# New orders of calls on four engines, and twenty filling products of TensorE instead of forty-eight

**Profile.** How to read it: one execution, slowest core, us unless ns; L and a number is a source line. 1 busy time by engine, 2 the same in 40 slices (tenths; PEclk the granted TensorE clock), 3 DMA queues, 4 the chain that set the end, 5 groups by cost and what they waited for, 6 DMA issues and landing times.

```text
span 56.8 us, 1883 instructions; the slowest of 8 cores (54.7 to 56.8 us)
## 1 busy us (share of the span) xinstructions
PE 48.9 (86%) x748; PEld 36.2 (64%) x748; DVE 40.7 (72%) x124; ACT 34.6 (61%) x85; POOL 44.0 (77%) x50
## 2 busy tenths in 40 slices
PE   3998879784789999999999999994994999999920
PEld 3987455531465444858996565673683899999900
DVE  1959986749995677597899668989586759009920
ACT  1722255699998989997041898993643879700000
POOL 6946992997898889989999999699398287994000
PEclk9999999999999999999999999999999999999999
DMA  0674999995008437587069999500000000000033
GB/s 0 159 108 128 296 236 247 304 404 204 0 0 254 102 65 106 60 119 120 22 248 257 231 234 199 114 0 6 12 0 0 12 0 0 0 12 0 0 95 90
DMA packets 5801, 6.31 MB, mean 111 GB/s; under 512 B 2448, under 2 KB 3856, under 8 KB 5792
## 3 DMA queue, kind: packets, MB, share of 16 engines
q1 hardware_dynamic: 5648, 6.08, 43.7%
q10 hardware_dynamic: 144, 0.10, 0.7%
HBM read 5.33 MB, written 0.59 MB: 104 GB/s over the span
## 4 chain that ended last, share of the span: by engine, by line
PE 65%; DMA 14%; ACT 9%; issue 4%; SPq 3%; DVE 1%
DMA stage<-w_in 14%; PE y_ps L1079 9%; PE y_ps L1081 8%; PE y_ps L1080 8%; PE out_ps L1308 7%; PE g_ps L1175 7%; ACT w_hi L531 4%; PE g_ps L1318 3%; PE g_ps L1231 3%; PE g_ps L1220 3%; PE g_ps L1294 3%; ACT elu_r L551 2%; ACT elu_e L547 2%; PE y_ps L1294 2%; PE out_ps L1193 2%
## 5 line engine op out<-in xcount | busy, mean ns | idle before, releaser
L404 POOL TENSOR_TENSOR acc_s<-acc_s,y_tmp 128x384 f32<-128x384 f32 x13 | 13.4, 1035 | 1.2 <-ACT y_tmp L587 0.5
L1079 PE MATMUL y_ps<-w_hi,xt_hi 128*128 128x384 f16 x32 | 10.5, 329 | 1.9 <-POOL w_lo L394 0.9
L587 ACT ACTIVATE y_tmp<-y_ps,rw 128x192 f32<-128x192 f32 x26 | 9.4, 424 | 4.4 <-PE y_ps L1081 4.3
L1080 PE MATMUL y_ps<-w_lo,xt_hi 128*128 128x384 f16 x32 | 10.4, 326 | 0.0
L1081 PE MATMUL y_ps<-w_hi,xt_lo 128*128 128x384 f16 x32 | 10.4, 326 | 0.0
L892 DVE SCALAR_TENSOR_TENSOR acc_v<-y_ps,rw,acc_v 128x192 f32<-128x192 f32 x22 | 8.1, 410 | 1.9 <-PE y_ps L1081 1.8
L437 POOL TENSOR_TENSOR mixed_lo<-mixed,mixed_hi 128x512 f16<-128x512 f32 x6 | 6.9, 1160 | 1.9 <-ACT mixed_hi L612 1.9
L394 POOL TENSOR_TENSOR w_lo<-stage,w_hi 128x768 f16<-128x768 f32 x4 | 6.7, 1690 | 1.7 <-ACT w_hi L531 1.7
L1079 PEld LDWEIGHTS y_ps<-w_hi,xt_hi 128*128 128x128 f16 x32 | 3.1, 97 | 5.9 <-DVE acc_v L888 1.5
L1091 PE MATMUL y_ps<-warm_bf 128*32 128x128 bf16 x48 | 5.2, 297 | 0.9 <-POOL warm_bf L361 0.9
L1091 PEld LDWEIGHTS y_ps<-warm_bf 128*32 128x32 bf16 x48 | 4.6, 137 | 0.9 <-POOL warm_bf L361 0.9
(11 more groups left out here) (167 smaller groups left out, 123.6 us busy)
## 6 DMA issues: line engine op xcount, KB each, us to landing
rw_spread<-rw_rows SPq DMA_DIRECT2D x4, 512.0 KB, 11.3
stage<-w_in SPq DMA_DIRECT2D x4, 384.0 KB, 8.2
out_pack<-out_pack_in SPq DMA_DIRECT2D x1, 722.0 KB, 10.7
v_rows<-v_ones SPq DMA_DIRECT2D x1, 288.0 KB, 2.4
v_blocks<-v_rows SPq DMA_DIRECT2D x4, 72.0 KB
x<-x_in SPq DMA_DIRECT2D x2, 128.0 KB, 2.9
lin_pack<-lin_pack_in SPq DMA_DIRECT2D x1, 256.0 KB, 5.5
q_groups<-q_t SPq DMA_DIRECT2D x4, 64.0 KB, 2.0
```

Source lines behind the costliest of these rows:

```text
L404: g.tensor_tensor(acc_s[:, i, :, :], acc_s[:, i, :, :], y_tmp[:, count % TMP, :, :], ALU.add)\
L587: a_.activation(dst, bank[:, u * W3:(u + 1) * W3], ACT.Copy, scale=rw[:, i, 2 * p + u:2 * p + u + 1]).then_inc(y_read["S"], 1)
L1079: t_.matmul(dst, lh, rh, start=True, stop=False)
L1080: t_.matmul(dst, lh, rl, start=False, stop=False)
```

**Starting point.**

- time, median of 3: 58.4 us (58.36 to 62.38)
- the profiled execution: 58.68 us
- its span on the slowest core (54.7 to 56.8 over the cores): 56.8 us
- PE busy: 48.9 us (86%)
- PEld busy (weight loads): 36.2 us (64%)
- POOL busy: 44.0 us (77%)
- DVE busy: 40.7 us (72%)
- ACT busy: 34.6 us (61%)
- chain that ended last: PE 65%; DMA 14%; ACT 9%; issue 4%; SPq 3%; DVE 1%

**Task.**

```python
xn = layernorm(x)
# attention 1: linear, 16 heads of 8
q, k, v = elu(xn @ Wq + bq) + 1, elu(xn @ Wk + bk) + 1, xn @ Wv + bv
for each token:  s += k v^T; z += k; values = (q s) / (q z + 1e-6)
attn = values @ Wo + bo
# attention 2: projections mixed over 16 experts
logits = normalize(xn) @ normalize(sim) - sigmoid(gates)
rw = softmax(where(mask > 0, relu(logits), -inf))    # two largest where none is positive
q, k, v = (einsum('bte,bted->btd', rw, einsum('btc,ecd->bted', xn, w)) for w in (q_proj, k_proj, v_proj))
a = softmax(causal(q k^T / 8)) @ v
ffn = einsum('bted,edc->btc', a[:, :, None, :] * rw[..., None], o_proj)
out = x + attn + ffn
```

**Modification.** All engines but SyncE get their calls in another order; no call is added or left out but for the filling products: `warm(30)`, `warm(10)` and `warm(8)` become `warm(16)`, nothing and `warm(4)`. A function `fill` is defined and not called.

```diff
--- before.py
+++ after.py
@@ -470,6 +470,7 @@
             w3_low(2)
             w3_low(3)
             y_add(0, 0)
+            eo_low()
             y_add(0, 1)
             y_add(0, 2)
             y_add(0, 3)
@@ -479,22 +480,21 @@
             y_add(1, 2)
             chain_carry(2)
             y_join(1)
-            eo_low()
             y_add(2, 0)
+            y_add(2, 1)
             chain_carry(3)
             qk_low(0)
+            y_add(2, 2)
+            qk_low(1)
+            y_join(2)
             add_carries()
-            y_add(2, 1)
-            qk_low(1)
-            y_add(2, 2)
-            y_join(2)
             y_add(3, 0)
             y_add(3, 1)
+            y_add(3, 2)
             qk_low(2)
-            y_add(3, 2)
             last_sum_s()
+            mixed_low(0, 0)
             qk_low(3)
-            mixed_low(0, 0)
             mixed_low(0, 1)
             mixed_low(1, 0)
             mixed_low(1, 1)
@@ -626,66 +626,66 @@
                               ACT.Copy).then_inc(probs_t_ready, 1)
 
 
+            xt_high(0)
             cast_identities()
-            xt_high(0)
+            xt_high(1)
             lin_high()
-            xt_high(1)
             w3_high(0)
             w3_high(1)
+            gate_exp()
             elu_exp(0)
-            gate_exp()
             elu_relu(0)
             w3_high(2)
+            w3_high(3)
             elu_exp(1)
             elu_relu(1)
-            w3_high(3)
             y_scale(0, 1)
             y_scale(0, 2)
-            keep_weights()
+            eo_high()
             y_scale(0, 4)
             y_scale(0, 5)
+            k_tokens()
+            keep_weights()
             y_scale(0, 7)
-            cast_future()
+            place_k(0)
+            place_k(1)
             y_scale(1, 1)
             y_scale(1, 3)
-            k_tokens()
-            place_k(0)
+            place_k(2)
             y_scale(1, 5)
             y_scale(1, 7)
-            eo_high()
-            place_k(1)
-            place_k(2)
-            qk_high(0)
             y_scale(2, 1)
             y_scale(2, 3)
             y_scale(2, 5)
+            cast_future()
+            y_scale(2, 7)
+            qk_high(0)
+            qk_high(1)
             keep_qk(0)
-            qk_high(1)
-            y_scale(2, 7)
             y_scale(3, 1)
+            y_scale(3, 3)
             soft_exp(0)
-            y_scale(3, 3)
+            y_scale(3, 5)
+            y_scale(3, 6)
+            probs_out(0)
             keep_qk(1)
-            probs_out(0)
-            y_scale(3, 5)
             qk_high(2)
-            y_scale(3, 6)
             soft_exp(1)
             mixed_high(0, 0)
             keep_qk(2)
             probs_out(1)
+            mixed_high(0, 1)
             qk_high(3)
             soft_exp(2)
-            mixed_high(0, 1)
             keep_qk(3)
+            mixed_high(1, 0)
             probs_out(2)
-            mixed_high(1, 0)
             mixed_high(1, 1)
+            keep_values()
             soft_exp(3)
-            keep_values()
             mixed_high(2, 0)
+            probs_out(3)
             mixed_high(2, 1)
-            probs_out(3)
 
         @block.vector
         def _(dve):
@@ -982,24 +982,24 @@
             token_stats(2)
             token_stats(3)
             mean_variance(2)
+            sigmoid_sum()
             mean_variance(3)
             guard_variance(1)
+            normalise(0)
+            normalise(1)
             sim_guard()
             variance_inverse()
-            normalise(0)
-            normalise(1)
+            normalise(2)
+            normalise(3)
             length_squared()
-            normalise(2)
             length_guard()
-            normalise(3)
             sim_diagonal()
-            sigmoid_sum()
+            sigmoid_inverse()
             xt_low(0)
+            xt_low(1)
             sim_scale()
             sim_high()
-            xt_low(1)
             sim_low()
-            sigmoid_inverse()
             scale_cosines()
             gate_logits()
             find_largest()
@@ -1010,60 +1010,60 @@
             weigh()
             total_weight()
             invert_total()
+            routing_weights()
             elu(0)
-            routing_weights()
+            values()
             y_add(0, 0)
+            y_add(0, 3)
             elu(1)
-            values()
-            y_add(0, 3)
-            place_k(3)
             y_add(0, 6)
             y_add(1, 0)
+            mask_states(0)
             y_add(1, 2)
+            place_k(3)
             y_add(1, 4)
+            mask_states(1)
             y_add(1, 6)
-            mask_states(0)
-            y_finish(0)
-            mask_states(1)
             y_add(2, 0)
             y_add(2, 2)
+            y_finish(0)
+            y_add(2, 4)
             mask_scores(0)
+            y_add(2, 6)
+            y_finish(1)
             mask_scores(1)
-            y_finish(1)
             mask_scores(2)
             mask_scores(3)
-            y_add(2, 4)
-            y_add(2, 6)
             y_add(3, 0)
+            y_add(3, 2)
             row_max(0)
-            y_add(3, 2)
             y_add(3, 4)
             y_finish(2)
-            row_max(1)
-            mix(0, 0)
-            mix(0, 1)
             y_add(3, 7)
             last_sum_v()
+            mix(0, 0)
+            row_max(1)
+            mix(0, 1)
+            la_guard(0)
+            la_inverse(0)
+            la_guard(1)
             y_finish(3)
-            la_guard(0)
+            la_inverse(1)
+            la_values(0)
+            la_values(1)
             row_max(2)
             mix(1, 0)
             mix(1, 1)
-            la_inverse(0)
-            la_guard(1)
+            row_max(3)
             invert_sums(0, 3)
-            la_inverse(1)
-            la_values(0)
-            la_values(1)
-            row_max(3)
             mix(2, 0)
             invert_sums(3, 4)
             mix(2, 1)
             mix(3, 0)
             mix(3, 1)
             mix(3, 2)
+            mix(3, 3)
             add_residual()
-            mix(3, 3)
             output(0)
             output(1)
             output(2)
@@ -1090,6 +1090,11 @@
                 for _ in range(count):
                     t_.matmul(y_ps[0][0:C, 0:P], warm_bf[:, :], warm_bf[:, 0:1].broadcast_to([P, P]),
                               start=True, stop=True)
+
+            def fill(count):
+                pe.wait_ge(elu_parts, 2)
+                for _ in range(count):
+                    t_.matmul(c_ps[0:C, 0:P], warm_bf[:, :], warm_bf[:, 0:1].broadcast_to([P, P]), start=True, stop=True)
 
             def xt(i):
                 return tile(xt_hi, i), tile(xt_lo, i)
@@ -1321,15 +1326,14 @@
                     last.then_inc(pairs_added, 1)
 
 
-            warm(30)
+            warm(16)
             sim_norms()
-            warm(10)
             x_transpose(0)
             x_transpose(1)
             x_transpose(2)
             x_transpose(3)
             sim_spread()
-            warm(8)
+            warm(4)
             gate_logits()
             project(0)
             project(1)
@@ -1340,68 +1344,68 @@
             y(0, 3)
             weights_transpose()
             y(0, 4)
-            k_to_tokens()
             y(0, 5)
             y(0, 6)
+            k_to_tokens()
             y(0, 7)
             y(1, 0)
             y(1, 1)
+            states(0)
             y(1, 2)
             y(1, 3)
+            states(1)
             y(1, 4)
             y(1, 5)
             y(1, 6)
             y(1, 7)
-            states(0)
-            states(1)
             y(2, 0)
             y(2, 1)
             y(2, 2)
+            y(2, 3)
+            y(2, 4)
+            y(2, 5)
             linear_scores(0)
+            y(2, 6)
+            y(2, 7)
             linear_scores(1)
-            y(2, 3)
             linear_scores(2)
             linear_scores(3)
-            y(2, 4)
-            y(2, 5)
-            y(2, 6)
+            y(3, 0)
+            la_before(0)
+            la_within(0)
             qk_transpose(0)
-            y(2, 7)
-            y(3, 0)
             y(3, 1)
-            soft_scores(0)
             y(3, 2)
             y(3, 3)
+            soft_scores(0)
             y(3, 4)
-            probs_transpose(0)
-            qk_transpose(1)
             y(3, 5)
             y(3, 6)
+            probs_transpose(0)
+            y(3, 7)
+            qk_transpose(1)
+            la_before(1)
+            la_within(1)
             attend(0)
+            la_before(2)
             soft_scores(1)
-            y(3, 7)
-            la_before(0)
-            la_within(0)
-            la_before(1)
-            la_before(2)
-            qk_transpose(2)
-            probs_transpose(1)
-            la_within(1)
-            soft_scores(2)
-            attend(1)
             la_within(2)
             la_before(3)
             la_within(3)
+            qk_transpose(2)
+            probs_transpose(1)
+            soft_scores(2)
```

(11 more changed lines are left out.)

**Effect.** New time over old: 1.0303, so slower.

The changed kernel takes 60.03 us (median of 4, 59.87 to 60.66), the kernel before 58.38 us (median of 4): the ratio is 1.0303, with a 95% interval of 1.0177 to 1.0429. It is slower, by about 1.65 us; whether by more than 2% the interval leaves open. The profiled execution took 60.09 us, its slowest core 58.3 us.

What follows compares the result with a forecast made beforehand. The prediction took TensorE, with its almost gapless chain of waits from about 16 us to 54.3 us, to bound the kernel. Head +0.5 and middle -0.9 summed to -0.4 us, giving 58.0 us, range 56.9 to 59.3.

Steps and rivals of the forecast that it cites:

- +0.5 us at the head: Head: elu and values delay the first product-bank read despite earlier routing weights; with the clock, about +0.5 us.
- -0.9 us in the middle: States and scores spread among expert products: half of 1.6 us of issue waits goes, and 0.1 us more.
- the end that had no term: Output stores after TensorE's chain: the prediction's sum held only head and middle, so no size was given.
- half of 1.6 us of waits for issue: Linear attention: two waits of 0.8 us each, put down to a burst of small products, would halve once split.
- the spreading of states and scores: Middle: placing them among the expert products gives the banks' readers time to catch up; 0.1 us beyond the issue waits.
- The removed fillers: They lie in waits for the gating, so removal frees nothing by itself; the clock is included in the head's +0.5 us.
- the 0.3 us of the fourth product: Head: first bank read near 14.1 us instead of 13.74, so the fourth product comes some 0.3 us later.
- the splitting of the burst: Linear attention: small products no longer come in one burst, so half of the 1.6 us of issue waits should go.
- The way to the other side: ScalarE casts eo and places keys before bank reads, stalling TensorE's expert products: 59.8 us; slower overall 0.14, no separate chance.

**Why the prediction was wrong.**

The prediction forecast 58.0 us with a range of 56.9 to 59.3; 60.03 us were measured. It saw a small gain: +0.5 us at the head and -0.9 us in the middle, and nothing at the end. Two of these steps failed, the middle and the end that had no term.

The main cause of the measured outcome is the new orders. With twenty fillers the kernel took 59.14 us with the orders of before (four executions, 58.93 to 59.50) and 60.03 with the new ones (59.87 to 60.66); with forty-eight fillers it took 58.4 and 61.08. With the new orders it was slower than before at every number of fillers tried (12: 59.98 us, 20: 60.03, 36: 61.40, 48: 61.08). Removing fillers alone, with the orders of before, cost 0.7 us (59.14 us, ratio 1.0163).

Below, the head is the time from TensorE's first transposition of x to its fifth expert product, the body from there to the start of the last output on VectorE, the tail from there to the end, in the mean of the eight cores of the profiled execution unless a core is named.

- **The middle, -0.9 us, failed.** The prediction expected half of 1.6 us of waits for issue to go, and 0.1 us more from the spreading of states and scores. The body grew by 0.31 us instead (37.50 to 37.81). The 1.6 us were those of one core, the only one that waited twice; in the mean the waits were 0.7 us. They did go, all of them. But the calls themselves became longer, which the sum did not have at all. On the slowest core of each execution the body is 0.83 us shorter, near the forecast, and that is luck: 1.6 us of waits gone, about 0.8 us of longer calls. TensorE's time from the fifth expert product on, on core 4 of each kernel, from start of call to start of the next (us, added up from the timelines):

```
                   before  after
la_before, within    3.41   3.08   (before: 0.6 waiting for issue)
probs_transpose      1.31   1.66
qk_transpose         1.20   1.32
attend               2.48   2.59
add_pairs            6.05   6.16
soft_scores          1.32   1.42
val_transpose        0.44   0.52
k_to_tokens          0.44   0.59
linear_scores        3.64   3.56
all                 37.27  37.92
```

  Without its wait for issue the core before needs about 36.7 us (37.27 - 0.6), the one after, which has none, 37.9: on this core the new orders cost about 1.2 us, in the mean of the eight 1.0. Some 0.6 us of it are two waits of TensorE for the softmax attention, for `probs` (0.2) and for `qk_t` (0.4), the second within the step of `probs_transpose`: behind the block of linear attention, TensorE has too little between a product of the softmax attention and the next that needs its result. The rest is in 0.1 us portions wherever calls have other neighbours; why each is longer was not tried. With the new orders only from tile 2 on, the four cores that did not wait for issue have bodies of 37.8 us; with the new orders only up to tile 1, the body without its waits is 37.1. So this belongs to the second half.
- **The removed fillers were forecast to cost 0.2 us by the clock.** That is the part of the +0.5 us at the head beyond the 0.3 us of the fourth product, and no run shows it as a term of the clock: with the old orders their removal made the head 0.1 us longer, with all eight cores projecting at 0.43 us a step and a granted clock of 1.00 in the head. Six of the eight had stepped by 0.38 to 0.43 us before, and the rows that the prediction read are of core 2, one of the two that had stepped by 0.22. What mattered is that 56 instructions less (28 products with their weight loads, x748 to x720 in the pages) move every block of code against the calls. With the old orders 48 to 20 fillers lengthened the body from 37.50 to 38.61 us, and padding alone, with no filler back, took it to 37.62. With the new orders the same removal shortened it from about 39.2 to 37.81 us: the wait for issue in the burst of `la_within` was gone. The wait for issue that the prediction put down to the burst thus was one for code, and it left by the removal of fillers and not by the splitting of the burst: with the new orders and 48 fillers it was there, 1.0 us and more on every core. Each such wait ended 2.2 to 3.0 us after the start of a 16 KB fetch of code.
- **The end, no term at all in the prediction, failed too.** In the profiled execution it sets the time: the tail of the slowest core was 2.48 us before and 4.69 after, while the head was 0.34 us longer and the body 0.83 us shorter. The last block of code was fetched ahead of the stores before, and among them after, on two cores: their last stores took 3.2 and 3.9 us instead of 1.7. Without that the slowest core would have been at 57.1 us instead of 58.3, and 56.8 before. The fetch met the stores on five of the 80 cores profiled, all in kernels with the new orders from tile 2 on, and these five have the late last stores; none of the 75 others has one. The packets of core 3 show how: the fetch is one packet of 16 KB from 55.45 to 56.36 us, no packet of the stores starts between 55.48 and 56.34, and then their last 32 packets of 512 bytes, a sixteenth of the 256 KB, follow one another until 57.45. On three of the other four late cores, too, the last 31 or 32 such packets start as the fetch ends. How often this happens in executions without a trace stays open, and its share in the 1.65 us was not isolated: with twelve fillers it was gone, and the time was 59.98 us, with other waits and a later start of three cores. Further, `add_residual` now stands behind the last `mix`, and the two stores are issued 0.51 us apart instead of 0.75; this goes with 1.8 us instead of 1.6 for the last store on undisturbed cores.
- **The head, +0.5 us, came out**: 0.42 us in the mean of the cores (10.08 against 9.66), 0.3 of it with the orders and 0.1 with the fillers. The reason given held, that elu and the values now stand ahead of the first read of a bank: on the slowest cores the routing weights come 1.2 us sooner and that read 0.5 us later (14.26 against 13.74, forecast near 14.1).
- **The way to the other side that the prediction named, 59.8 us by stalls on banks that ScalarE reads late,** was near in time and wrong in its cause: no wait of TensorE's matmuls on banks that ScalarE reads is among the waits of after.

In the mean of the eight cores the sum is 0.42 in the head, 0.31 in the body (about 1.0 for the orders less 0.7 of waits for code) and 0.71 in the tail, 0.2 of it on every core.

**What to carry to other kernels.**

Where TensorE runs long straight code, look at the waits for issue and the instruction packets of the DMA: here a break belonged to a place in the code, and adding or removing even idle instructions far ahead moved it (28 products less: from `la_within` to `qk_transpose`). So a change of orders and one of length must be judged apart. Keep bursts of tiny products, and the last stores, away from the places where a block is fetched, or test the same kernel at two or three lengths before a verdict on an order. And look at all cores before a term rests on the clock or the waits of one.

**What the runs showed of the hardware.**

- Waits of TensorE for nothing but issue took 0.2 to 1.9 us, and all 81 of them behind 16 us ended 2.2 to 3.0 us after the start of a 16 KB fetch of its code; of one execution, the same code stood 1.3 to 1.9 us for issue on four cores, and 0.8 us on the other four.
- On eight of 80 cores the granted clock fell to half for over 3 us within 2.2 us of the end of such a wait, and the body took 40.2 to 41.6 us instead of 37.8 to 39.8 on the other cores of the same kernels. TensorE had stood still for 1.3 to 1.7 us before each fall, but seven other cores had stood as long and kept 1.00.
- A 16 KB fetch of code among the stores goes with 64 KB landing in 3.2 to 3.9 us instead of 1.6 to 2.3. The windows of core 3 of after (third column from the right: the granted clock; then the DMA share and GB/s) show the stores' packets pause while the fetch lasts and a remainder follow slowly; behind 55.6 us it is 34 packets, 0.02 MB (of the queue q1, from the DMA view):

```profile
54.50:55.00 0.50, 0.00 (x0) 0.00 (x0) 0.00 (x0) 0.00 (x0) 0.00 (x0) 1.00 0.96 279
55.00:55.50 0.50, 0.00 (x0) 0.00 (x0) 0.00 (x0) 0.00 (x0) 0.00 (x0) 1.00 0.77 216
55.50:56.00 0.50, 0.00 (x0) 0.00 (x0) 0.00 (x0) 0.00 (x0) 0.00 (x0) 1.00 0.00 0
56.00:56.50 0.50, 0.00 (x0) 0.00 (x0) 0.00 (x0) 0.00 (x0) 0.00 (x0) 1.00 0.03 3
56.50:57.00 0.50, 0.00 (x0) 0.00 (x0) 0.00 (x0) 0.00 (x0) 0.00 (x0) 0.67 0.08 11
57.00:57.50 0.50, 0.00 (x0) 0.00 (x0) 0.00 (x0) 0.00 (x0) 0.00 (x0) 0.50 0.06 18
```

```profile
q1 hardware_dynamic: 34, 0.02, 3.1%
```

- 112 fulfilled waits, in two stretches where TensorE would have stood idle for over 1 us all the same (1.94 and 1.19 us on core 1 with the old orders), delayed what followed by 1.7 us (first transposition of x at 7.81 instead of 6.13 us in the mean), which is about 15 ns a wait.
